# The first expert tile's W1 products placed directly behind its turn, ahead of the sixth group's prefix

### What does this kernel compute?

```python
x = x + tanh(rotate(x) @ weight @ aux_weight1 @ aux_weight2 + bias)   # 32 batches of 128 tokens, 128 wide
h = layernorm(x + up(relu(down(x))))          # one of 8 profiles (weights) per batch
xf = h.reshape(-1, D)                         # 4096 tokens
logits = xf @ Wr.T + br
expert_idx = jnp.argmax(logits, axis=-1)      # one of 8 experts per token
h = relu(einsum('td,efd->etf', xf, W1) + b1)  # 128 -> 512
y = einsum('etf,edf->etd', h, W2) + b2        # 512 -> 128
out = x + y[expert_idx, arange(tokens)]
```

### What does the change do?

The wait for ScalarE's copies of the first part (`s_x1c`) and tile 0's W1 products (`hidden(0, 1)`) move from the place behind `turn_y` of group 7 to directly behind tile 0's turn, ahead of `prefix` of group 5. `hidden(0, 1)` waits for the first staged expert and for the copied turned tile 0. Nothing else moves.

```diff
                     pe.wait_ge(s_tiles, 1)
                     pe.wait_ge(s_zc, GROUPS)
                     turn_tile(0, 16)
+                    pe.wait_ge(s_x1c, GROUPS)
+                    hidden(0, 1)
                 if (stage_name, g) == ("prefix", GROUPS - 2):
                     hidden(1, 2, 1)
                     turn_tile(2, 16)
                 if (stage_name, g) == ("xn", GROUPS - 1):
                     expert = loaded(PE, tile_e, 0, EXPERTS - 1)
                     pe.wait_ge(d_experts, 48)
-                    pe.wait_ge(s_x1c, GROUPS)
-                    hidden(0, 1)
                     turn_tile(1, 16)
                 if (stage_name, g) != ("prefix", GROUPS - 1):
                     steps[stage_name](g)
```

### What does the profiler show before the change?

One profiled execution on the slowest core, in us unless ns is written; L12 is line 12 of the kernel. 1 busy time (PEld: TensorE's weight loads), 2 busy tenths in 40 slices (PEclk: granted clock), 3 DMA queues, 4 the chain that ended last, 5 costly groups with the idle time before them and its releaser, 6 DMA issues. The chain is left out here.

```text
span 160.4 us, 4649 instructions
## 1 busy us (share of the span) xinstructions
PE 140.7 (88%) x1183; PEld 134.8 (84%) x1183; DVE 117.5 (73%) x494; ACT 75.0 (47%) x230; POOL 103.6 (65%) x150
## 2 busy tenths in 40 slices
PE   5958989998998956799798499999999998998991
PEld 5848979998897955699696399999999998997991
DVE  1579636979999699869881357877877887686650
ACT  3587694694673507136363024444444444243430
POOL 6962732518777777886787865557557655554754
PEclk9999999999999999659999659999999999999999
DMA  4777677758999412525387343343334233333200
GB/s 117 178 200 210 175 238 194 201 151 248 394 412 401 160 68 92 177 100 139 111 246 253 106 120 99 85 117 101 88 93 132 83 97 110 84 90 103 66 26 0
DMA packets 19365, 24.32 MB, mean 152 GB/s; under 512 B 4321, under 2 KB 15587, under 8 KB 19218
## 3 DMA queue, kind: packets, MB, share of 16 engines
q1 hardware_dynamic: 14898, 17.37, 37.4%
q0 software_dynamic: 2832, 6.50, 11.8%
q10 hardware_dynamic: 1616, 0.21, 0.9%
HBM read 16.51 MB, written 8.01 MB: 153 GB/s over the span
## 5 line engine op out<-in xcount | busy, mean ns | idle before, releaser
L433 POOL DMA_INDIRECT out<-res,ids x39 | 38.9, 998 | 15.7 <-issue 13.3
L752 PE MATMUL bank<-tileT,stage 128*128 128x128 f32 x312 | 44.7, 288 | 2.4 <-DVE hT L1128 2.1
L560 ACT ACTIVATE hT<-bank,stage 128x128 f32<-128x128 f32 x78 | 24.4, 365 | 46.3 <-PE bank L752 46.3
L752 PEld LDWEIGHTS bank<-tileT,stage 128*128 128x128 f32 x312 | 40.6, 203 | 3.4 <-DVE hT L1128 2.3
L763 PE MATMUL bank<-w_s,hT 128*128 x312 | 42.8, 282 | 0.0
L418 POOL DMA_INDIRECT expert_rows<-payload,slot x32 | 33.1, 1033 | 12.3 <-issue 7.9
L763 PEld LDWEIGHTS bank<-w_s,hT 128*128 128x128 f32 x312 | 39.0, 197 | 0.3
L1113 DVE TENSOR_SCALAR stage<-w_s 128x644 f32 x36 | 19.7, 548 | 9.5 <-DVE hT L1128 4.9
L1128 DVE TENSOR_SCALAR hT<-bank,stage 128x128 f32<-128x128 f32 x66 | 20.0, 344 | 5.4 <-PE bank L752 4.9
L1183 DVE TENSOR_TENSOR res<-bank,resid 128x128 f32<-128x128 f32 x39 | 11.0, 281 | 8.2 <-DMA out<-res,ids 5.4
L429 POOL TENSOR_TENSOR ids<-rows,zero_i 128x1 int32<-128x1 int32 x39 | 7.7, 200 | 11.3 <-DVE res L1183 8.6
(11 more groups left out here) (129 smaller groups left out, 209.2 us busy)
## 6 DMA issues: line engine op xcount, KB each, us to landing
rows<-expert_rows SPq DMA_DIRECT2D x39, 130.0 KB, 2.1
cond_s<-in_cond SPq DMA_DIRECT2D x32, 130.0 KB, 2.2
w_s<-in_w SPq DMA_DIRECT2D x1, 2064.0 KB
x1T<-in_xT SPq DMA_DIRECT2D x8, 256.0 KB, 3.3
w_s<-in_w SPq DMA_DIRECT2D x1, 2048.0 KB
expert_rows<-pad SPq DMA_DIRECT2D x8, 130.0 KB, 2.6
out<-res,ids POOLq DMA_INDIRECT x39
expert_rows<-payload,slot POOLq DMA_INDIRECT x32, 2.8
```

The lines of the kernel that those rows point to most:

```text
L433: pool.indirect_dma_start(out=out_rows, out_offset=bass.IndirectOffsetOnAxis(ap=ids[:, i:i + 1], axis=0), in_=res[:, k, :], in_offset=None ...
L560: op = nc.scalar.activation(hT[:, k, c * P:(c + 1) * P], ps_lo[:, c * P:(c + 1) * P], ACT.Relu, bias=stage[:, k, FF + c:FF + c + 1])
L752: op = nc.tensor.matmul(half[:, c * P:(c + 1) * P], stage[:, k, c * P:(c + 1) * P], tileT[:, k, :], start=True, stop=True)
```

### What were the times without the change?

| what | value |
|---|---|
| time, median of 3 runs (lowest to highest) | 161.17 us (160.92 to 161.55) |
| the profiled execution | 162.18 us, span 160.4 us |
| busy share of the span | PE 88%, DVE 73%, POOL 65%, ACT 47% |
| granted clock, 64 to 68 and 68 to 72 us | 0.69 and 0.50 |
| granted clock, 88 to 92 and 92 to 96 us | 0.68 and 0.50 |
| granted clock, 96 to 100 and 100 to 104 us | 0.97 and 1.00 |
| eight W1 matmuls of a tile, at 93.86 and at 98.80 us | 1.92 and 1.06 us |

### Faster or slower?

The edit cost 0.8% of the run time.

The changed kernel takes 162.83 us (median of 26 runs, 161.05 to 166.72); the kernel before took 161.57 us over as many runs on the same chips. The ratio is 1.008, with a 95% interval of 1.0051 to 1.0108: about 1.3 us longer (0.8 to 1.7), inside the predicted range and the way that was forecast, at half of the predicted size.

A forecast was written before the change was run, and what follows sets the result against it. No engine bound by busy time where the change acts; a chain of small steps from TensorE to VectorE to GpSimd. 161.2 + 2.5 = 163.7 us, range 162.2 to 164.8.

The forecast's parts named there:

- The prefix would start behind the copy and eight products.: TensorE, sixth group: prefix waits for ScalarE's copy, ending 67.01 us, then eight products; starts about 68.9 us. Products about 0.6 us earlier.
- The products take 2.05 us at half clock and the prefix 0.55 us, so VectorE is late by 2.5 us.: Sixth group: prefix ends near 69.45 us; VectorE's slot step moves from 66.92 to about 69.5 us, by 2.5 us.
- All of that goes through VectorE's queue.: VectorE normalises the next group only behind the sixth group's slots, through the last two groups; the whole 2.5 us is passed on.
- GpSimd has about 1.3 us of slack for the sixth group and none for the seventh.: GpSimd's scatters: about 1.3 us slack for the sixth group; for the seventh it already idled 0.74 us until slots at 75.65 us.
- The last scatter sets TensorE's restart, and TensorE is full from there on.: Late tiles' rows load behind the last scatter (87.87 us); TensorE idles until 91.80 us, then is full; whole 2.5 us arrives.
- The other side, a shorter idle stretch around 90 us and no half clock behind it,: GpSimd's slack swallows half the delay, TensorE's earlier tiles move by all of it: time near 160.5 us; faster given 0.04.
- my rival for the cause: From the experiments: the products' new place costs TensorE itself, by the copy wait and half clock lasting to 77 us, not 72.

### Why was the prediction right, and where it was too large?

The main cause, outright: the W1 products do not fill a wait, they make one. When tile 0's rows land at 66.2 us the prefix of the sixth group is ready to run; with the products ahead of it VectorE waits 2.58 us for the prefix (0.54 before), its slot step comes 2.08 us later, and 1.83 us of that arrive at GpSimd's last scatter (89.70 us instead of 87.87), behind which the late tiles' rows are loaded and TensorE restarts. The kernel went from 161.57 to 162.83 us.

Point by point:

- *The prefix would start behind the copy and eight products.* Right: TensorE idled 0.46 us for ScalarE's copy and ran the products from 67.01 us, 0.64 us sooner than before (0.6 was said), to no use.
- *The products take 2.05 us at half clock and the prefix 0.55 us, so VectorE is late by 2.5 us.* The mis-sized term. The products took 1.76 us, the prefix 0.41 us from the start of its first matmul to the end of its last, and the delay was 2.08 us. The granted clock was still 1.00 up to 67 us and 0.82 from 67 to 67.5 us before it was 0.50. That is not the gain of a place 0.64 us sooner: in the execution that the prediction was read from, the clock was 0.50 from 66 us on, at the new place too. The clock fell later in this execution than in that one, and nothing in the prediction allowed for that.
- *All of that goes through VectorE's queue.* Nearly: 0.24 us came back, as VectorE's idle time ahead of its first residual shrank from 0.94 to 0.66 us, and its pick of the seventh group was 1.84 us late. That the queue of VectorE is the path is shown: with the products still ahead of the prefix, but y's turn ahead of them and the slots computed later, the wait was gone and the last scatter came 0.2 to 0.4 us later than before instead of 1.8; a twin with the products behind the prefix had its last scatter within 0.3 us of that. (In these kernels it is GpSimd's own queue, from the sixth group's slots on, that sets the last scatter.) With the products run twice, the pick was 3.54 us late and the last scatter 3.53.
- *GpSimd has about 1.3 us of slack for the sixth group and none for the seventh.* Right in the main: 1.03 us of the delay was swallowed and then none; the sixth group's first scatter came 1.05 us later (69.92 instead of 68.87) under slots 2.08 us late, the seventh's 1.84 us later, the whole delay of its slots.
- *The last scatter sets TensorE's restart, and TensorE is full from there on.* The first half is right: five fills on GpSimd that made its last scatter 2.15 us later, with nothing else changed, made the restart 2.10 us later and cost 2.9 us (1.5 to 4.2). The second half was too strong: TensorE stands now and then in the late tiles until a tile's rows land, 1.3 us in the profiled execution before and 0.3 us in that after. The pair of profiles is 2.76 us apart at the restart (94.56 against 91.80 us: the changed kernel's came 4.9 us behind its last scatter, the other's 3.9) and 0.94 us apart at TensorE's last matmuls; of the 1.82 us that came back, about 1.4 are the late row loads (two before, one after) and 0.5 a shorter stretch of half clock behind the restart.
- *The other side, a shorter idle stretch around 90 us and no half clock behind it,* did not come: TensorE waited 1.61 us for the rows at the restart, 0.60 before, and the clock was granted at 0.50 from 92 to 96 us in both.

The longer half clock of the changed kernel (0.50 from 74 to 76 us, where before had 1.00) was my rival for the cause, as a cost of TensorE's own. It does not carry the loss: with the products between the prefix and y's turn the clock was back sooner than before (0.94 from 70 to 72 us), and the kernel was still 1.0% longer (0.1 to 1.9%), its VectorE having waited 1.36 us for y's turn and its last scatter being 1.29 us late.

The Trainium skill, "Trainium Architecture — The Big Picture", section "What this means for kernel authors", says that the engines are independent, and that a matmul holds up VectorE only where a semaphore stands between them. The trace agrees, with VectorE's wait of 2.58 us: the products hold nothing that VectorE was waiting for, but the semaphore that it did wait for is given by an instruction behind them in TensorE's order.

What stays open: 1.83 us at the last scatter became 1.3 us (0.8 to 1.7) in the time. The difference of 0.1 to 1.0 us is of the size of what late row loads take from one execution to the next (0.3 and 1.3 us here), but it was not isolated. The clock is a second candidate: in the kernel with VectorE freed (y's turn ahead of the products, the slots later) it stayed at 1.00 and the eight products took 1.13 us instead of 1.76, so in an execution of the changed kernel with that clock the delay would be an estimated 0.6 us smaller; how many of the 26 had it is not known. And the path is shown in the traces up to TensorE's restart. In the times, delaying GpSimd alone and running the products twice are clearly longer than before, but the kernel with VectorE freed (0.8 us over before, and 1.7 when timed again) is not told apart from the changed one (1.3 us), so that freeing VectorE gives the time back is not shown.

### What carries over to other kernels?

Before work is moved up in an in-order queue, look at the first instruction that it overtakes: if that one is ready to run and another engine stands waiting for it, the moved work is added to that engine's chain, whatever it gains where it came from. An idle gap ahead of the new place is no room for the moved work when the gap ends for both at the same moment: here the rows of tile 0 ended it, and the overtaken prefix could have run at once. And follow the delay to the next engine that has no idle time left (here GpSimd, back to back from the seventh group's slots to the last scatter): that is where a local delay becomes the kernel's.

### What was not expected of the hardware?

- The granted clock falls in some executions and not in others, at the same place and with nearly the same gaps. Ahead of tile 0's turn TensorE had idled 1.62, 1.38 and 1.13 us in the kernel before, and the clock was 0.50 from 66 to 72 us; in the kernel with VectorE freed it had idled 1.63, 1.52 and 1.23 us, and the clock stayed at 1.00 through that stretch, the eight products taking 1.13 us. The Trainium skill, "TensorE: Matmul & The Clock Gate", Part 1, says that the clock goes by how busy the engine has been lately, and calls the count of slow matmuls at a kernel's start run-variable; the fall to 0.50 behind the gaps agrees with the first, and here the variation from run to run stands in the middle of a kernel.
- At the start, eight matmuls (L644) of the first group took 1.13 us in the profiles of before and after (at 9.26 and 9.16 us) and 2.08 us in those of three experiments (9.74 us with VectorE freed, 9.86 and 9.96 us with GpSimd late and with the products twice), where nothing had been changed; the profile gives the granted clock as 1.00 in all of them. It is in these three that tile 0's turn was 1.7 to 1.9 us later. So part of the scatter between executions is made in the first 14 us.
